# Attention and FP4 feed-forward layer: own PSUM banks for projections and half diagonal tiles, first projections ahead of the first unit, softmax reciprocal on a 128x8 block through DRAM

**Profile.** How to read it: one execution, slowest core, us unless ns; L and a number is a source line. 1 busy time by engine, 2 the same in 40 slices (tenths; PEclk the granted TensorE clock), 3 DMA queues, 4 the chain that set the end, 5 groups by cost and what they waited for, 6 DMA issues and landing times.

```text
span 1457.5 us, 17732 instructions; the slowest of 8 cores (1448.2 to 1457.5 us)
## 1 busy us (share of the span) xinstructions
PE 1199.2 (82%) x5344; PEld 438.2 (30%) x5344; DVE 1054.0 (72%) x1230; ACT 765.8 (53%) x899; POOL 152.6 (10%) x289
## 2 busy tenths in 40 slices
PE   1667777777778777878787776899999999999995
PEld 0222222222222222222222211334444444444442
DVE  4367777777678777877787882437998888888872
ACT  1226767667667667777788894672122112211321
POOL 1000001001001001010001000451011001100101
PEclk8899999999999999999899987999999999999998
DMA  9326325324224234344243388877334323433322
GB/s 152 65 80 108 90 78 109 78 66 103 77 67 104 79 87 98 90 107 103 80 108 91 100 198 249 301 220 242 81 81 109 91 79 76 121 81 81 79 77 64
DMA packets 172144, 158.46 MB, mean 109 GB/s; under 512 B 136722, under 2 KB 136722, under 8 KB 171156
## 3 DMA queue, kind: packets, MB, share of 16 engines
q1 hardware_dynamic: 164132, 127.97, 33.7%
q0 software_dynamic: 7920, 29.36, 8.8%
HBM read 102.78 MB, written 34.08 MB: 94 GB/s over the span
## 4 chain that ended last, share of the span: by engine, by line
PE 57%; DVE 18%; issue 10%; DMA 6%; ACT 5%; POOL 2%; SPq 1%; DVEq 0%; POOLq 0%; ACTq 0%
PE ps L921 18%; PE ps L530 12%; PE ps L990 9%; PE ps L461 7%; PE ps L402 7%; PE ps L397 4%; DMA wtr<-wqo 3%; DVE Q L432 2%; DVE SD L476 2%; DVE AVs L545 2%; DVE KT L416 1%; DVE V L409 1%; DVE wqo L237 1%; ACT Q L425 1%; DVE wst L230 1%
## 5 line engine op out<-in xcount | busy, mean ns | idle before, releaser
L515 ACT ACTIVATE PT<-ps,tab 128x1024 bf16<-128x1024 f32 x384 | 414.6, 1113 | 201.6 <-PE ps L461 200.5
L530 PE MATMUL ps<-PT,V 128*128 128x512 bf16 x1024 | 329.4, 404 | 43.7 <-DVE AVs L545 20.4
L461 PE MATMUL ps<-Q,KT 64*128 64x512 bf16 x1024 | 197.8, 397 | 118.5 <-DVE Q L432 44.3
L402 PE MATMUL ps<-xTs,wqk 128*128 128x512 bf16 x512 | 158.8, 421 | 56.3 <-DVE SD L476 22.7
L476 DVE TENSOR_TENSOR SD<-ps,tab 128x1024 f32<-128x1024 f32 x128 | 156.3, 1221 | 57.8 <-PE ps L461 57.6
L921 PE MATMUL ps<-wgT,x1qT 128*128 128x512 bf16 (+1 forms) x768 | 168.4, 362 | 3.9 <-ACT sg L931 3.7
L921 PE MATMUL ps<-wuT,x1qT 128*128 128x512 bf16 (+1 forms) x768 | 168.8, 363 | 0.0
L990 PE MATMUL ps<-wdT,hqT 128*128 128x512 bf16 x704 | 156.2, 382 | 2.7 <-DMA hqT<-hq 2.7
L461 PEld LDWEIGHTS ps<-Q,KT 64*128 64x128 bf16 x1024 | 49.2, 93 | 324.9 <-issue 324.8
L530 PEld LDWEIGHTS ps<-PT,V 128*128 128x128 bf16 x1024 | 78.9, 101 | 210.9 <-issue 179.3
L773 ACT ACTIVATE junk<-ring 128x1024 bf16<-128x1024 f32 x22 | 23.2, 1054 | 217.7 <-DVE ring L998 199.4
(11 more groups left out here) (79 smaller groups left out, 1096.7 us busy)
## 6 DMA issues: line engine op xcount, KB each, us to landing
ring<-x_scr SPq DMA_DIRECT2D x32, 512.0 KB, 5.0
wst<-wg SPq DMA_DIRECT2D x22, 512.0 KB, 4.1
wst<-wu SPq DMA_DIRECT2D x22, 512.0 KB, 4.5
wst<-wd SPq DMA_DIRECT2D x16, 704.0 KB, 5.2
out<-ring POOLq DMA_DIRECT2D x16, 512.0 KB, 6.1
wg_scr<-wtr SPq DMA_DIRECT2D x22, 256.0 KB, 4.8
wu_scr<-wtr SPq DMA_DIRECT2D x22, 256.0 KB, 2.0
wd_scr<-wtr SPq DMA_DIRECT2D x16, 352.0 KB, 2.4
```

Source lines behind the costliest of these rows:

```text
L402: fn = lambda e, i=i, w=w: e.matmul(out=pt, lhsT=w[:, i, :], rhs=xT[:, c, i, :], start=(i == 0), stop=(i == NCT - 1))
L461: tok = op(TE, k0, lambda e, r0=r0, half=half: e.matmul(out=pt[:, half * 512:(half + 1) * 512], lhsT=KT[sl][r0:r0 + 64, kt * 128:(kt + 1) ...
L515: f = op(AC, k0, lambda e: e.activation(out=PT[ri], in_=src, func=AF.Exp, scale=scl), [tok, pt_free[ri], t_tab])
L530: tok = op(TE, ka, lambda e, half=half: e.matmul(out=ps_ab[half], lhsT=VV[g][:, kt, hp % 4, 64 * half:64 * half + 128], rhs=PT[ri][:, half ...
```

**Starting point.**

| | before |
|---|---|
| measured, median of 3 (range) | 1457.56 us (1457.38 to 1459.59) |
| profiled execution: its own time, span of the slowest core | 1459.01 us, 1457.5 us |
| spans of the 8 cores | 1448.2 to 1457.5 us |
| TensorE matmuls busy | 1199.2 us (82%) |
| VectorE busy | 1054.0 us (72%) |
| ScalarE busy | 765.8 us (53%) |
| GpSimd busy | 152.6 us (10%) |
| one logarithm of the denominator (two a unit), one exponential of it (one a unit), 140 to 860 us | 592 ns, 619 ns |
| issue to landing: wqk from DRAM (256 KB), transpose of a weight block | 5.5 us, 3.4 us |

**Task.**

```python
# x (8, 2048, 1024) f32, weights (1024, 1024); 16 heads of 64; alpha = 0.01
q, k, v = (x @ W.T + b, split in heads)
scores = einsum('bqhd,bkhd->bhqk', q, k) * 64 ** -0.5
scores = scores * exp(-alpha * |i - j|)
attn = softmax(scores, axis=-1)
x = layernorm(x + einsum('bhqk,bkhd->bqhd', attn, v) @ Wo.T + bo)
# FFN: every operand is rounded to FP4 (E2M1) in blocks of 16 and back
gate, y = fp4_linear(x, w_gate), fp4_linear(x, w_up)      # w: (2816, 1024)
x = layernorm(x + fp4_linear(silu(gate) * y, w_down))     # w: (1024, 2816)
```

**Patch.** Projections get one PSUM bank (4) and diagonal tiles another (5), one head's half (512 columns) at a time; each half has a matmul and a VectorE product of its own. All V projections of the first group, all K and three Q projections of the first pair of heads stand ahead of the first unit, spread over six banks. The 64 columns of ones per head are cut to 8, shared by both heads. At the end of a unit VectorE copies both accumulators in full (128 partitions each); one row of each, the denominators, goes to DRAM, comes back as 128 x 8, VectorE takes the reciprocal, and that goes to DRAM and back, copied to 64 partitions a head; GpSimd then multiplies in two halves. The rounding of the weights starts before the first unit, and the engines other than the DMA queue no longer wait for the last normalisation at the start of the next stage, but where they use it. Matmuls with V are placed some half a tile later in the order.

```diff
-        VW = NTT * 4 * 192
+        VW = NTT * 4 * 144
         Vt = [sb("V0", VW, BF16, O_R1 + 16 * KB), sb("V1", VW, BF16, O_R2)]
-        VV = [v.rearrange("p (k n d) -> p k n d", n=4, d=192) for v in Vt]
-        KT = [sb("KT0", T, BF16, O_R1 + 40 * KB), sb("KT1", T, BF16, O_R2 + 24 * KB)]
...
-        AVs = [sb("AVs0", QC, F32, O_EV), sb("AVs1", QC, F32, O_C + 3 * KB)]
-        recD = sb("recD", QC, F32, O_EV + 2 * KB)
+        PT = [sb(f"PT{i}", 2 * QC, BF16, O_R2 + (31 + 2 * i) * KB) for i in range(PTR)]
+        SD = [sb(f"SD{i}", 2 * QC, F32, O_R2 + (41 + 4 * i) * KB) for i in range(2)]
+        AVs = [[sb(f"AV{h}{i}", QC, F32, O_EV + (4 * i + 2 * h) * KB) for h in range(2)]
+               for i in range(2)]
+        recD = sb("recD", QC, F32, O_EV + 8 * KB)
+        cD = sb("cD", 8, F32, O_C + 192)
+        cR = sb("cR", 8, F32, O_C + 224)
...
-        for v in VV:
-            for k in range(NTT):
-                t_one = op(DV, -95.5, lambda e, v=v, k=k: e.memset(v[:, k, :, 64:128], 1.0))
+        for v in Vt:
+            t_one = op(DV, -95.5, lambda e, v=v: e.memset(
+                v.rearrange("p (k d) -> p k d", d=72)[:, :, 64:72], 1.0))
...
+        first_jobs = []
+        for c in range(NQC):
+            if c < 2:
+                first_jobs.append(("Q", 0, c))
+            first_jobs.append(("K", 0, c))
+            first_jobs += [("V", 0, t) for t in range(4 * c, 4 * c + 4)]
+        first_jobs.append(("Q", 0, 2))
         jobs = {u: [] for u in range(NU)}
-        jobs[0] = ([("K", 0, 1)] + V0[0:3] + [("K", 0, 2)] + V0[3:8] + [("K", 0, 3)] + V0[8:11]
-                   + [("Q", 0, 1)] + V0[11:16])
-        jobs[1] = [("Q", 0, 2), ("Q", 0, 3), ("K", 1, 0)]
-        jobs[2] = [("Q", 1, 0), ("K", 1, 1)]
-        jobs[3] = [("Q", 1, 1), ("K", 1, 2), ("K", 1, 3)]
+        jobs[0] = [("K", 1, 0), ("K", 1, 1)]
+        jobs[1] = [("Q", 0, 3), ("K", 1, 2)]
+        jobs[2] = [("Q", 1, 0), ("K", 1, 3)]
+        jobs[3] = [("Q", 1, 1)]
         vj = [("V", 1, t) for t in range(NTT)]
-        for u in range(4, NU - 2):
-            jobs[u] = [("Q", (u + 2) // 4, (u + 2) % 4)]
+        for u in range(NU - 2):
+            if u < 16:
+                jobs[u] += vj[:1]
+                vj = vj[1:]
+            if u < 4:
+                continue
+            jobs[u] += [("Q", (u + 2) // 4, (u + 2) % 4)]
             if u // 4 + 1 < NP:
                 jobs[u].append(("K", u // 4 + 1, u % 4))
-            if u < 16:
-                n = 2 if u % 3 == 0 else 1
-                jobs[u] += vj[:n]
-                vj = vj[n:]
-        assert not vj
-        free_tok = [[], [], []]
-        free_at = [-1e9, -1e9, -1e9]
-        pfree = [([], -1e9), ([], -1e9)]
-        pbank = [0]
+        free_tok = [[], []]
+        free_at = [-1e9, -1e9]
+        bank = lambda i: ps[:, 512 * i:512 * (i + 1)]
+        bfree = {i: ([], -1e9) for i in range(6)}
+        PB, DB = 4, 5
...
-        def put_proj(job, keys):
+        def put_proj(job, keys, bi=PB):
             kind, a_, b_ = job
-            bank = pbank[0] % 2
-            pbank[0] += 1
-            ft, fa = pfree[bank]
-            pt = sc_ps[2][:, bank * 512:(bank + 1) * 512]
+            ft, fa = bfree[bi]
+            pt = bank(bi)
...
-                    out=VV[g][:, tt].rearrange("p n (h d) -> p n h d", d=64)[:, :, 0::2, :],
+                    out=VV[g][:, tt].rearrange("p n (h d) -> p n h d", d=72)[:, :, :, 0:64],
...
+            bfree[bi] = ([f], ke)
...
+            buf = (j - j // 4) % 2
+            n = 1 if kt < 4 * qc else 2
...
+        def put_diag(u, j, half, nominal):
+            hp, qc = units[u]
+            kt = tiles[u][j]
+            ft, fa = bfree[DB]
+            need = ft + [q_tok[(hp, qc, 0)], k_tok[(hp, kt // 4)]]
+            k0 = max([nominal, fa + 0.02] + [t.at + 0.02 for t in need])
+            r0 = 64 * half
+            pt = bank(DB)
+            tok = op(TE, k0, lambda e: e.matmul(
+                out=pt, lhsT=KT[hp % 2][r0:r0 + 64, kt * 128:(kt + 1) * 128],
+                rhs=QR[u % 3][0][r0:r0 + 64, :], start=True, stop=True,
+                tile_position=(r0, 0)), need)
+            slot_last[hp] = tok
+            q_last[u] = tok
+            n = (sd_n[0] // 2) % 2
+            if half == 0:
                 sd_list.append((u, j))
-                x0 = 384 - 128 * (j // 4)
-                km = k0 + 0.1
-                if sd_exp[n] is not None:
-                    km = max(km, sd_exp[n].at + 0.02)
-                f = op(DV, km, lambda e: e.tensor_tensor(
-                    out=SD[n].rearrange("p (h q) -> p h q", h=2),
-                    in0=pt.rearrange("p (h q) -> p h q", h=2),
-                    in1=toep[:, x0:x0 + 512].unsqueeze(1).broadcast_to([128, 2, 512]),
-                    op=ALU.mult), [tok, t_tab, sd_exp[n], t_bo if u == 0 else None])
-                free_tok[buf], free_at[buf] = [f], km
-                if buf == 2:
-                    pfree[0] = pfree[1] = ([f], km)
-                s_tok[(u, j)] = (f, SD[n], n, km, None)
-            else:
-                s_tok[(u, j)] = (tok, pt, None, k0, buf)
-                free_at[buf] = 1e9
+            sd_n[0] += 1
+            x0 = 384 - 128 * (j // 4)
+            old = sd_exp[n]
+            km = max(k0 + 0.3, old.at + 0.02 if old is not None else -1e9)
+            f = op(DV, km, lambda e: e.tensor_tensor(
+                out=SD[n][:, half * 512:(half + 1) * 512], in0=pt, in1=toep[:, x0:x0 + 512],
+                op=ALU.mult), [tok, t_tab, old, t_bo if u == 0 else None])
+            bfree[DB] = ([f], km)
+            s_tok[(u, j)] = (f, SD[n], n, km, None)
...
-            ka = max([k0 + (1.2 if first else 0.6), av_at[0] + 0.02]
+            ka = max([k0 + (2.1 if first else 1.1), av_at[0] + 0.02]
                      + [t.at + 0.02 for t in need if t is not None])
+            if first and u > 0:
+                need = need + evac[u - 1]
+                ka = max([ka] + [t.at + 0.02 for t in evac[u - 1]])
             for half in range(2):
-                if first and u > 0:
-                    need = need + evac[u - 1][half]
-                    ka = max([ka] + [t.at + 0.02 for t in evac[u - 1][half]])
                 tok = op(TE, ka, lambda e, half=half: e.matmul(
-                    out=ps_ab[half], lhsT=VV[g][:, kt, hp % 4, 64 * half:64 * half + 128],
+                    out=ps_ab[half], lhsT=VV[g][:, kt, hp % 4, 8 * half:8 * half + 128],
                     rhs=PT[ri][:, half * 512:(half + 1) * 512], start=first, stop=last),
-                    need, signal=half == 1 or last)
-                need = []
-                if last:
-                    av_half[half] = tok
+                    need if half == 0 else [], signal=half == 1)
             av_at[0] = ka
             pt_free[ri] = tok
             av_last[hp] = tok
             if last:
-                s = u % 2
-                ev = []
-                for half in range(2):
-                    lo, hi = slice(64 * half, 64 * half + 64), slice(64 - 64 * half, 128 - 64 * half)
-                    cp = op(DV, ka + 0.1 + 0.01 * half, lambda e, half=half, lo=lo: e.tensor_copy(
-                        out=AVs[s][lo, :], in_=ps_ab[half][lo, :]),
-                        [av_half[half], norm.get(u - 2)])
-                    ln = op(AC, ka + 0.9 + 0.01 * half, lambda e, half=half, lo=lo, hi=hi:
-                            e.activation(out=recD[lo, :], in_=ps_ab[half][hi, :], func=AF.Ln),
-                            [av_half[half], norm.get(u - 1)])
-                    ev.append([cp, ln])
-                rc = op(AC, ka + 1.9, lambda e: e.activation(
-                    out=recD, in_=recD, func=AF.Exp, scale=-1.0), [ln])
-                evac[u] = ev
-                norm[u] = op(PO, ka + 2.0, lambda e: e.tensor_tensor(
-                    out=attnT[:, hp, qc * QC:(qc + 1) * QC], in0=AVs[s], in1=recD,
-                    op=ALU.mult), [cp, rc])
-        av_half = [None, None]
-        put_proj(("Q", 0, 0), [-9.0] * 8)
-        put_proj(("K", 0, 0), [-8.0] * 8)
+                put_norm(u, ka, tok)
+        d_n1 = sem("dN1")
+        d_n2 = sem("dN2")
+        d_n3 = sem("dN3")
+        d_n4 = sem("dN4")
+        recip = [None]
+        def put_norm(u, ka, av):
+            hp, qc = units[u]
+            s = u % 2
+            ev = []
+            for half in range(2):
+                ev.append(op(DV, ka + 0.1 + 0.01 * half, lambda e, half=half: e.tensor_copy(
+                    out=AVs[s][half], in_=ps_ab[half]), [av, norm.get(u - 2)]))
+            evac[u] = ev
+            for half, row in enumerate((64, 56)):
+                t1 = op(PO, ka + 0.5, lambda e, half=half, row=row: e.dma_start(
+                    out=den_d[s:s + 1, half * QC:(half + 1) * QC],
+                    in_=AVs[s][half][row:row + 1, :]), ev, sem=d_n1, k=16)
+            t2 = op(PO, ka + 0.6, lambda e: e.dma_start(
```

(139 more changed lines are left out.)

2 lines of the change are left out of this document (removed).

**After the run.** Change in run time: -3.3%.

| | before | changed |
|---|---|---|
| measured, median (range) | 1457.56 us (1457.38 to 1459.59) | 1410.37 us (1407.12 to 1411.72) |
| ratio, 95% interval | | 0.9669 (0.9646 to 0.9692), about 48 us less |
| profiled execution: own time, span of the slowest core | 1459.01, 1457.5 us | 1410.03, 1408.5 us |
| spans of the 8 cores | 1448.2 to 1457.5 us | 1391.1 to 1408.5 us |

What follows compares the result with a forecast made beforehand. Pace was taken as set by in-order waits at shared banks, no engine being full; afterwards VectorE and TensorE limit. 1457.6 - 64 (steady) - 15 (opening) - 3 (seam) + 3 (round trips) = 1379 us, range 1340 to 1430.

Steps and rivals of the forecast that it cites:

- Steady attention: Attention units: parted banks remove most in-order waits between projections and diagonal tiles, 2.3 us a unit, 28 units, -64 us.
- The waits: Steady attention: TensorE and projections wait on each other at shared banks, 108.5 us over 720 us, 3.8 us a unit.
- ScalarE, forecast as off the limit: Steady attention: ScalarE loses logarithm and exponential, about 1.8 us a unit; VectorE and TensorE become the limit.
- The opening: Start of kernel: 29 exponentials done at about 112 us instead of 140 us, -28 us, of which 15 counted.
- The bare count of matmuls: Opening: 23 projections of 8 matmuls back to back, about 20 to 70 us, then 1.8 units of 23 us: -28 us.
- the reasons given: Opening, why only 15 of 28 us count: activations must arrive first, and later units get more projection work.
- The tail: End of attention into the next stage: only the seam, about -3 us, was named there; round trips were +3 us overall.
- the seam: Passage to the next stage: TensorE no longer held for the last normalisation, about -3 us.
- the round trips: Denominators through DRAM: VectorE's in-order queue may wait for two transfers, +3 us.
- the risk: Transfers ahead of the reciprocal take some 7 us each: 6 us longer in 32 units, 1570 us at worst; slower: 0.12.

**Why the prediction was right in direction and range, and where it was mis-sized.**

The kernel went from 1457.6 to 1410.4 us, ratio 0.9669 (0.9646 to 0.9692). The forecast was 1379 us with a range of 1340 to 1430.

**The main cause of the gain is the PSUM banks.** Before, diagonal score tiles and projections used the same two banks, so TensorE waited for VectorE to empty a projection before a diagonal tile could start, and the other way round: 108.5 us in 720 us of attention. Put back alone, with all else as changed, the shared banks brought those waits back (44.9 us for Q, 25.4 for K, 25.5 us ahead of projections) and took the kernel to about 1468 us: 58 us slower, and 10 us slower than before any change. (That run also had each diagonal tile whole again and both kinds of work at their old places, so the 58 us are for the banks with the order that goes with them.) With the normalisation on ScalarE in both, shared against parted banks is 0.9746 against 0.9481 of the time before, 39 us. With a bank each, a unit takes 22.6 us instead of 24.5, and TensorE's idle time over 27 units is 92 us instead of 151.

**Steady attention, forecast -64 us, all of it from the waits at the shared banks, 2.3 us in each of 28 units: the sum is close, in part by luck.** Units 1 to 28 went from 25.4 to 22.6 us each, -76.1 us. About 50 us of it is the banks, 1.9 us a unit. The other 26 us came without them: with shared banks and the old normalisation, but projections moved ahead of the first unit and later ones spread evenly, and the weight rounding started earlier, these units took 24.5 us each. The forecast counted nothing for that order. Without these 26 us the kernel would have taken, by estimate, some 1436 us, above the stated range.

**The waits shrank, but did not go.** They were taken to be 3.8 us a unit, of which most would go. The waits for evacuated projections went, and another took half of their place: with one bank for both halves of a diagonal tile, the second half's matmul waits for VectorE's product of the first (53.7 us from 140 to 740 us). TensorE's idle time fell from 5.4 to 3.4 us a unit.

**TensorE's busy time a unit also fell,** from 20.0 to 19.2 us over units 1 to 28, where the forecast left it out. That isn't the banks: with shared banks and the rest of the change it was 18.9 us. Part of it is that four fewer projections fall into these units (66 instead of 70); the rest stays open. (The window 400 to 700 us alone shows 20.1 and 18.8 us, but the changed kernel is further on by then and has fewer V projections in it.) The granted clock from 400 to 700 us was 0.96 to 0.98 on the eight cores against 0.94. It isn't the main cause: with the banks shared it was 0.96 to 0.98 in this window as well, and a unit took 1.9 us longer. By the Trainium skill, "TensorE: Matmul & The Clock Gate", section "HAM oscillation — how this bites in real kernels", idle gaps put the array back to its slower clock; the trace agrees: in the 25 us hole described below the granted clock was 0.60, the mean of a stretch at both levels (1.2 and 2.4 GHz), and 1.00 in the dense 22 us ahead of it.

**ScalarE, forecast as off the limit: right.** Taking the logarithm and exponential away (1.8 us a unit) brought next to nothing in the steady units: 22.8 us a unit with them, 22.6 without, and 24.5 in both cases with shared banks.

**The opening, forecast -15 us: right.** Unit 1 was done 14.7 us earlier (134.0 against 148.7 us). The bare count of matmuls had promised 28 us. Its first part held: the early projections were done at 67.8 us (forecast 70). The rest was lost right behind them, and not for the reasons given (activations, more projections later): TensorE waited 3.7 us for VectorE, and then from 73.5 to 85.5 us for the product of the first half diagonal tile, which stood on VectorE behind two of the blocks of weight rounding that are now placed so early. So the 15 us are right by a cut that was a guess.

**The tail was the step that failed: forecast 0 (-3 for the seam, +3 for the round trips), measured +41.8 us from unit 28 to the end.** The sum priced the denominators' round trips as a small wait spread over all units, and named 6 us a unit as the risk. In units 1 to 27 the price was small, if above the 3 us: the first hops took 1.6 us in the median and at most 4.4 us on any core, VectorE waited 15.4 us in all from 140 to 740 us, and with the reciprocal on GpSimd these units took 9 us less together (13 us on the mean of the cores). Most of the price fell on one unit. At the end of attention the loads of the next stage start, 2 MB of wo, 5.5 MB of wgT and 2 MB of x, and the 4 KB of unit 29's denominators took 20.7 us among them, the hops behind them 7.2, 6.5 and 6.2 us. TensorE, VectorE and ScalarE stood for nearly 25 us. Then the loads of wuT and x waited for the last normalisation, which had itself slid back, and TensorE stood another 24 us in the output projection. Four runs bear on it. With the normalisation back on ScalarE the tail is 618.4 us instead of 664.4, at ratio 0.9481, 27 us faster than the change. With wo and wgT not loaded (and other data read in their place) the first hop takes 6.9 us and the tail 637.2 us, at ratio 0.9551; what is left above 618 us goes with TensorE's 18.9 us wait for x rows, whose loads stand behind the last normalisation (9.4 us with the normalisation on ScalarE). With the reciprocal on GpSimd instead of VectorE the hole moves from attention into the output projection (42 us at once) and the tail stays at 664.0 us: not VectorE's place in line is the cost but the length of the chain, at whose end the next loads wait. With the wuT loads released before the last normalisation they slow that round trip (its first hop from 1.6 to 5.8 us) and only 6 us are won, ratio 0.9629.

The small transfers go out on GpSimd's queue and most of the bulk on SyncE's. By the Trainium skill, "DMA: Bandwidth & Descriptors", section "Issuing engines are not separate DMA queues", transfers of all engines run on the same 16 DMA engines and interleave. The runs agree: beside loads on SyncE's queue alone, a first hop took 6.9 us (2 MB of x) and 5.8 us (wuT), against 1.6 us undisturbed. The rest of the 20.7 us points to wo, ahead of it on its own queue: on all 32 cores of the four profiled kernels that load wo beside these round trips, the hop (11.6 to 20.7 us) ends right behind wo, with the next transfer issued 0.9 to 1.8 us after wo has landed. From these rows one can estimate that with wo elsewhere the hop would take some 6 us, 14 us less; no run moved wo alone.

**What the change is made of,** in time against before: early and redistributed work with the rest of the order -37 us, banks -39 us, normalisation through DRAM +27 us. The last two depend on the order in which they are added: with shared banks the normalisation costs 47 us, and with it in place the banks bring 58 us. The first of these was run as a whole, so whether the redistributed projections, the earlier rounding or the later place of the matmuls with V carries it stays open; 23 of its 37 us lie in units 1 to 15, where the projections were moved.

**What to carry to other kernels.**

Two kinds of work that share a PSUM buffer wait for each other's evacuation even if no engine is full; look for matmuls released by the evacuation of another kind, and give each kind a bank, if need be in halves. Before a computation is replaced by a round trip through DRAM, look at the transfers running at its worst moment, not at the median landing time: a chain of small hops is cheap until a bulk load is put beside it, or, worse, ahead of it on its own queue, and what waits at its end pays. An engine that is 83% busy (ScalarE here, with the logarithm and exponential) need not be on the path, and relieving it may buy nothing.

**What the runs showed of the hardware that was not expected.**

- A 2 KB transfer lands in 1.6 us in most of attention, in 4.9 to 7.1 us beside loads on another engine's queue, and in 11.6 to 20.7 us behind 2 MB on its own queue with loads on the other beside it. It then lands within 2 us of the 2 MB; the DMA engines were busy the whole time (share 1.01, 247 GB/s).
- The granted clock from 140 to 400 us was 0.94 on all eight cores before, 0.97 to 0.99 in the changed kernel, 0.99 to 1.00 with parted banks and the normalisation on ScalarE, and 0.90 to 0.96 with shared banks and the rest of the change: fewer short waits of TensorE went with a higher clock. From 400 to 700 us the same shared banks had 0.96 to 0.98, and shared banks with the normalisation on ScalarE 0.92 to 0.97 and then 0.94 to 0.95, so the link isn't a firm one.
